# Two loads of a head in one place, layer norm in two halves, and a row tile in a weight buffer: a transformer layer on eight cores

## What was changed

K and V of a head are both loaded before tile 2 of the head two earlier. The sums of the last four tiles of layer norm move out of the attention loop to behind the casts of the first four; ScalarE squares four tiles, takes the root, and does the same for the other four, before it scales any. The eighth tile of rows lies in the second buffer of `w2` weights, whose load moves from before the shared expert into it. The wait for the row stores moves from before `mul(0)` to before `mul(6)`, where an arena tile is zeroed, and the sixteen zero stores are issued after that, from whole rows.

```diff
@@ SyncE
         def x1r(tt):
-            return ar(tt * H, H)
+            return ar(tt * H, H) if tt < 7 else wsbufs[1][:, 0:H]
...
-                    if idx == 0 and h + 2 < NH:
+                    if idx == 2 and h + 2 < NH:
                         load_k(h + 2)
-                    elif idx == 4 and h + 2 < NH:
                         load_v(h + 2)
...
-                for a in range(2 * CAP // 128):
-                    E.dma_start(out=d_y[a * 128:(a + 1) * 128, :].rearrange("p (k c) -> p k c", c=512),
-                                in_=ZERO.unsqueeze(1).to_broadcast([128, 4, 512])).then_inc(s_yz, 16)
                 E.wait_ge(s_addr, 1)
                 E.dma_start(out=d_yaddr, in_=scratch(1280, 512)[0:1, :].bitcast(I32)).then_inc(s_addrd, 16)
+                E.wait_ge(s_zero, 1)
+                for a in range(2 * CAP // 128):
+                    E.dma_start(out=d_y[a * 128:(a + 1) * 128, :], in_=xrow(3)).then_inc(s_yz, 16)
@@ GpSimd
-                for wj in range(2):
-                    load_w2(wj)
+                load_w2(0)
                 for j in range(11):
                     load_w13(j + 4)
+                    if j == 5:
+                        E.wait_ge(s_x1, 16 * NT)
+                        load_w2(1)
...
                     if j == 13:
                         E.wait_ge(s_list, 16)
                         E.wait_ge(s_x1, 16 * NT)
+                        E.wait_ge(s_yz, 16 * (2 * CAP // 128))
@@ VectorE, the attention loop
-                    if i - LAG - 1 >= STEPS - 8:
-                        E.drain()
-                        ln_sum(i - LAG - 1 - (STEPS - 8))
+                    if STEPS - 8 <= j < STEPS - 4:
+                        E.drain()
+                        ln_sum(j - STEPS + 8)
...
                 for g in range(2):
+                    if g == 1:
+                        for idx in range(4, 8):
+                            ln_sum(idx)
                     ln_stats(0, g)
@@ VectorE, the shared expert
-                E.wait_ge(s_x1, 16 * NT)
                 mul(0)
                 place()
                 for j in range(1, 11):
-                    if j == 4:
+                    if j == 6:
                         E.wait_ge(s_addrd, 16)
-                        E.wait_ge(s_yz, 16 * (2 * CAP // 128))
+                        E.wait_ge(s_x1, 16 * NT)
+                        E.memset(xrow(3), 0.0).then_inc(s_zero, 1)
                     mul(j)
@@ ScalarE
-                ln_squares(0)
+                ln_squares(0, 0)
+                ln_std(0, 0)
+                ln_squares(0, 1)
+                ln_std(0, 1)
                 for idx, tt in enumerate(SEQ):
-                    if idx % 4 == 0:
-                        ln_std(0, idx // 4)
                     E.wait_ge(s_cast, idx + 1)
```

More of the change, by code:

```diff
@@ L142, in build_program @@
         s_yz = sem("s_yz")
+        s_zero = sem("s_zero")
         s_addrd = sem("s_addrd")
@@ L183, in build_program @@
         XR0, CB0, H0 = 0, 8192, 14336
-        ZERO = ar(H0 + 10080, 512)
         GWS = ar(H0 + 11008, 256)
@@ L597, in _ @@
                 E.memset(tlist[:], 4095)
-                E.memset(ZERO, 0.0)
                 for i in range(3):
@@ L678, in ln_stats @@
                     E.drain()
+                for i in range(STEPS + LAG + 1):
+                    j = i - LAG - 1
+                    if i < STEPS:
+                        peak(i)
+                    if j >= 0:
+                        total(j)
+                    E.drain()
+                    if i < STEPS:
+                        shift(i)
+                    if j >= 0:
+                        add_out(j)
+                    if STEPS - 8 <= j < STEPS - 4:
+                        E.drain()
+                        ln_sum(j - STEPS + 8)
                 for g in range(2):
+                    if g == 1:
+                        for idx in range(4, 8):
+                            ln_sum(idx)
                     ln_stats(0, g)
@@ L898, in _, with ln_squares @@
                                      bias=stv[:, 8 + i % 8:9 + i % 8], scale=SCALE).then_inc(s_exp, 1)
-                def ln_squares(n):
-                    for idx, tt in enumerate(SEQ):
+                def ln_squares(n, g):
+                    for idx in range(4 * g, 4 * g + 4):
+                        tt = SEQ[idx]
                         if n == 0:
@@ L960, in _ @@
                                 turned(e + 1, turn_after(g, i))
-                ln_squares(1)
+                ln_squares(1, 0)
                 ln_std(1, 0)
+                ln_squares(1, 1)
                 ln_std(1, 1)
```

## The computation

```python
x = L0_attn_x                                   # (4, 2048, 2048) f32, 16 heads of 128
x = _layernorm(x + attention(x))                # causal, q = k = v = x
x = _layernorm(x + moe(x))                      # 16 experts, top 6, plus a shared expert

def attention(x):
    v = x.reshape(B, L, 16, 128).transpose(0, 2, 1, 3)
    scores = einsum('bhqd,bhkd->bhqk', v, v) / sqrt(128)
    p = softmax(where(causal, scores, -inf))
    return einsum('bhqk,bhkd->bhqd', p, v)

def moe(x):
    scores = softmax(x @ gate_w.T)
    topk_w, topk_ids = top_k(scores, 6)         # weights normalized
    out = sum over experts e of combine[:, e] * swiglu(x, w13[e], w2[e])
    return out + swiglu(x, sw13, sw2)
```

## Baseline

| what | value |
|---|---|
| time, median of 3 | 3030.63 us (lowest 3023.67) |
| profiled execution: its own time, span of its slowest core | 3027.78 us, 3026.0 us |
| TensorE matmul busy | 2476.3 us (82%) |
| VectorE, ScalarE, GpSimd busy | 1163.8, 707.2, 558.5 us |
| busy TensorE, its granted clock and the DMA engines over the span | rows below |

### One profiled run, no edit

One profiled execution on the slowest core, in us unless ns is written; L12 is line 12 of the kernel. 1 busy time (PEld: TensorE's weight loads), 2 busy tenths in 40 slices (PEclk: granted clock), 3 DMA queues, 4 the chain that ended last, 5 costly groups with the idle time before them and its releaser, 6 DMA issues. The chain is left out here.

```text
span 3026.0 us, 52434 instructions; the slowest of 8 cores (2992.5 to 3026.0 us)
## 1 busy us (share of the span) xinstructions
PE 2476.3 (82%) x22821; PEld 1703.4 (56%) x22869; DVE 1163.8 (38%) x1699; ACT 707.2 (23%) x1022; POOL 558.5 (18%) x611
## 2 busy tenths in 40 slices
PE   4666538999998989888898888988889898888990
PEld 2433314444447567565676657666576675757660
DVE  4777832120132243333424334343332433334246
ACT  2544530000001212212122121221212222121212
POOL 1111002400001121121312112121221211212101
PEclk7878769999999999999999999998999999999995
DMA  9999897434438999999989999899898998989853
GB/s 277 219 210 209 154 204 181 81 76 86 82 67 155 160 191 174 170 175 173 190 163 174 170 173 182 165 184 170 171 185 159 195 166 173 174 170 196 163 123 136
DMA packets 298984, 501.23 MB, mean 166 GB/s; under 512 B 206337, under 2 KB 244609, under 8 KB 258050
## 3 DMA queue, kind: packets, MB, share of 16 engines
q0 software_dynamic: 79344, 361.97, 66.3%
q1 hardware_dynamic: 218402, 135.44, 17.9%
q10 hardware_dynamic: 1008, 0.46, 0.1%
HBM read 799.67 MB, written 88.17 MB: 293 GB/s over the span
## 5 line engine op out<-in xcount | busy, mean ns | idle before, releaser
L515 PE MATMUL pb_big<-xt,wb 128*128 128x0 bf16 (+1 forms) x12672 | 1309.3, 268 | 201.5 <-DVE arena L807 69.5
L515 PEld LDWEIGHTS pb_big<-xt,wb 128*128 128x128 bf16 x12672 | 1037.7, 101 | 408.8 <-DVE arena L807 78.3
L530 PE MATMUL pb_big<-ws,arena 128*128 128x0 bf16 (+1 forms) x4224 | 572.3, 281 | 56.2 <-DVE arena L807 41.2
L807 DVE TENSOR_TENSOR arena<-sg,pb_big 128x512 bf16<-128x512 f32 x396 | 254.1, 683 | 774.5 <-PE pb_big L515 734.8
L931 ACT ACTIVATE sg<-pb_big 128x512 f32<-128x512 f32 x396 | 215.1, 595 | 1360.0 <-PE pb_big L515 1105.9
L530 PEld LDWEIGHTS pb_big<-ws,arena 128*128 128x128 bf16 x4224 | 269.8, 98 | 313.3 <-DVE arena L807 44.4
L833 DVE SCALAR_TENSOR_TENSOR stream<-arena,comb,stream 128x2048 f32<-128x2048 bf16 x128 | 300.3, 2349 | 320.2 <-DMA arena<-yrows,cidx 320.1
L530 PE MATMUL pb_small<-ws,arena 128*128 128x0 bf16 (+1 forms) x2112 | 291.1, 281 | 27.6 <-DVE arena L807 16.5
L326 POOL DMA_DIRECT2D wb<-w13t x176 | 98.1, 558 | 794.8 <-PE pb_big L515 787.9
L530 PEld LDWEIGHTS pb_small<-ws,arena 128*128 128x128 bf16 x2112 | 136.4, 98 | 155.3 <-DVE arena L807 17.8
L938 ACT ACTIVATE xt<-pbtB 128x1024 bf16<-128x1024 bf16 x128 | 131.2, 1025 | 377.7 <-PE pbtB L544 325.4
(11 more groups left out here) (111 smaller groups left out, 1123.9 us busy)
## 6 DMA issues: line engine op xcount, KB each, us to landing
wb<-w13t POOLq DMA_DIRECT2D x176, 1024.0 KB
ws<-w2t POOLq DMA_DIRECT2D x64, 1408.0 KB, 12.4
yrows<-arena SPq DMA_DIRECT2D x512, 128.0 KB, 4.3
wb<-sw13t POOLq DMA_DIRECT2D x22, 1024.0 KB
wb<-xk SPq DMA_DIRECT2D x16, 1024.0 KB, 6.3
wb<-xv SPq DMA_DIRECT2D x16, 1024.0 KB, 6.4
ws<-sw2t POOLq DMA_DIRECT2D x8, 1408.0 KB, 10.4
stream<-xmy SPq DMA_DIRECT2D x8, 1024.0 KB, 7.9
```

What stands on the lines that cost most here:

```text
L515: ins = E.matmul(dst, wbuf[:, part * 2048 + hc * 128: part * 2048 + (hc + 1) * 128], rhs, start=(hc == 0), stop=(hc == 15), skip_group_che ...
L530: ins = E.matmul(dst, ar(H0 + ici * 1024 + t * 128, 128), rhs, start=(ici == 0), stop=(ici == IC - 1), skip_group_check=True)
L807: ins = E.tensor_mul(hcol(k, half), sgs[half][:], pbs[2 + half][:, 0:512])
```

## Expected

The prediction took different limits for attention and layer norm, and TensorE from the shared expert to the end. It summed 26 + 2 + 9 = 37 us, so 2994 us, range 2965 to 3022.

## Timing with the edit

New time over old: 0.9897, so faster.

The changed kernel takes 3003.27 us (median of 8) where the kernel before takes 3030.86 (median of 8): 27.6 us less, ratio 0.9897 with a 95% interval of 0.9876 to 0.9918. In one of the eight executions before and in two of the eight after, the cores of a die ran at a lower granted clock; the ratio and the times of the experiments leave such executions out, and without them the two medians are 3030.7 and 3000.6 us, 30.1 us apart. The profiled execution took 3000.42 us; its slowest core is core 0 (2998.6 us). Core 5, which the earlier trace rows show, took 2992.9 us.

The account below looks back on a forecast made before the run.

Parts of the forecast that it names:

- The removed wait: Shared expert, first product: VectorE's 39.5 us wait for row stores goes, and with it TensorE's standstill; all 26 us expected.
- Layer norm: Before the gate: four sums of 2.29 us leave the path before the first casts, return behind them; 2 us arrive.
- Both loads in one place: Attention: putting a head's two loads side by side removes no bytes from the ring; 9 us counted, uncertain.
- gaps: Attention: each change between transposes and a load may cost time of its own; half of these would go.
- The feared starving of the transposes: Attention: 2 MB of loads in one piece outlast the transposes' buffers, 3 us a head, 42 us, ending at 3045 us.
- A shift carries through to the end: From the shared expert on: TensorE is the limit to the end, so all 26 us of the wait arrive.

## Looking back

### Why the prediction was nearly right

The prediction added up three gains ahead of the experts, 26 us for a wait, 2 us for layer norm and 9 us for the loads of attention, and took it that all 37 would arrive at the end. The three came in at 27.0, 2.1 and 9.2 us. What it had wrong is the end: of 38.4 us won, 29.8 were left there.

**The removed wait, put at 26 us: right, and the main cause.** Before, VectorE held its first product of the shared expert until the stores of all 1024 rows had landed, because the eighth row tile lay where that product writes, and TensorE stood still behind it for 26.1 us. The stretch that this touches goes from the first projection of the shared expert (`m1`) to its second projection (`m2`); with the change it is 27.0 us shorter. Further kernels were compared with a base, which is the kernel before with the experts' rows stored at fixed addresses. With the wait removed and only what belongs to it moved, the stretch fell from 183.2 to 155.8 us on six of eight cores, and the time by 28.5 us. With the wait alone put back into the changed kernel, the stretch went from 156.2 to 173.2 us and the time from 2997.4 to 3021.6 (on another chip, where the kernel before takes 5 us more). The excess over 26 us fits the clock. Core 5 of the kernel before, by windows: us, then busy time and instructions of TensorE's matmuls and weight loads, VectorE, ScalarE and GpSimd, granted clock, DMA share, GB/s.

```profile
428.60:435.60 7.00, 7.00 (x37) 3.00 (x33) 0.00 (x0) 0.00 (x0) 0.00 (x0) 1.00 1.03 190
435.60:461.60 26.00, 0.03 (x1) 0.00 (x0) 1.26 (x2) 0.00 (x0) 0.00 (x0) 0.56 1.01 223
461.60:466.60 5.00, 4.92 (x13) 1.85 (x14) 4.09 (x19) 1.09 (x2) 0.00 (x0) 0.55 1.09 385
466.60:480.60 14.00, 14.00 (x67) 6.37 (x65) 5.37 (x18) 1.09 (x2) 0.53 (x1) 1.00 1.12 273
```

In the 26 us pause the granted clock fell from 1.00 (2.4 GHz) towards 0.5 (1.2 GHz), and for 5 us after it TensorE did 13 matmuls, where at full clock it does 67 in 14 us: about 2 us more for the same matmuls. With the pause that makes 28 us, and on core 5 the stretch is 28.1 us shorter. The sum had left this out. It also spoke of the stores alone: with the wait put back but the zero fill and a weight load still late, 10 of the 27 us did not come back, as the stores then landed in 43 us instead of 53.

**Layer norm, put at 2 us: right.** Four sums were to leave the path before the first four casts, which would start about 8 us earlier, and come back behind them, so that only 2 us reach the gate. Counted from the last scores of attention, an event that these sums do not move, the first casts came after 28.2 us before and after 19.8 with the change, the second casts after 39.3 and 36.5, the gate after 53.2 and 51.1: 8.4, 2.8 and 2.1 us earlier. Counted from the last product with the values the gate seems to gain nothing (35.0 and 35.1 us), because that product itself waited for the sums on VectorE and comes 2.2 us earlier without them. All three kernels with the new order take 50.8 to 51.1 us from the last scores to the gate, all five without it 53.1 to 53.7.

**Both loads in one place, put at 9 us with half of the "gaps" saved: the size held, the mechanism only in part.** The prediction weighed that the queue saves nothing against a gap at each change between the transposes and a load, half of which would go. The last scores of attention came 9.2 us earlier; on the base with fixed stores it was 13.8 us, with the loads alone as with the whole change, so the 9 was partly luck. Two neighbouring loads do land sooner, in some 9 us against two of 6.4. But the same pair two tiles earlier, before tile 0 instead of tile 2, gained 0.6 us a head instead of 1.5. That the place counts was not in the prediction; what makes it count is open. The feared starving of the transposes, 3 us a head, did not come.

**"A shift carries through to the end": only part of it did.** The step that failed is this one, that TensorE is the limit from the shared expert to the end. On the mean of the cores 38.4 us were won at the start of the experts and 29.8 us at the end; the time fell by 30.1 us over the executions that the ratio counts. The stage between is 8.5 us longer. In the trace after, six of eight cores have a stretch in it with 147 to 158 us at a granted clock of 0.81, which no core had before. Core 0, three windows around its stretch, columns as above:

```profile
2260.00:2420.00 160.00, 135.60 (x1451) 101.06 (x1455) 54.75 (x64) 35.84 (x58) 29.56 (x34) 0.94 0.91 171
2420.00:2580.00 160.00, 151.59 (x1387) 112.86 (x1389) 53.58 (x61) 32.47 (x52) 33.60 (x39) 0.79 0.87 162
2580.00:2740.00 160.00, 136.96 (x1478) 108.81 (x1480) 60.96 (x67) 34.38 (x56) 34.17 (x39) 0.92 0.94 174
```

In the middle window TensorE was busy 152 us instead of some 136; in the other two it stood idle for some 24 of 160 us, so it is not the only limit of this stage. The windows cut the work at different places, so their numbers of matmuls do not give the loss; the experts do, as a core has the same tokens in both kernels. The two experts in which the stretch lies took 13.8, 5.3, 0.2, 9.4, 7.8 and 6.4 us longer than before on the six cores, 7.2 on the mean, where two neighbouring experts without a stretch differ by 0.4 us on the mean, with a standard deviation of 3.3. Over eight cores this is 5.4 of the 8.5 us. The other 3 us are open: between two kernels with fixed stores, neither with such a stretch, this stage differs by -15 to +37 us on single cores. The whole change on the base with fixed stores had no such stretch, and its experts' stage was still 5 us longer than that of its base; over the eight traces this stage spreads by about 21 us, 12 of them among kernels of the same stores. Whether the change brings such stretches, or any loss in this stage, is open.

The total was off by 9 us (2994 against 3003.27), inside the range. Some 7 of them are the 8.5 us lost behind, less the 1.4 that came on top of the 37; the rest lies between 3003.27 and the 3000.6 us of the executions that the ratio counts.

### What to carry to other kernels

A wait that hangs on where a buffer lies is worth looking for wherever an engine with much still to do stands idle once: here one row tile in the place of the first output cost 27 us, and the cure was another buffer; less traffic beside the transfer made up 10 of them at most. Work moved off a path comes back if something later needs it before the same event: count to the event that needs all tiles, not to the first one. Begin a stretch at an event that the change cannot move: from the last product with the values layer norm seemed to gain nothing, from the last scores it gained the 2 us foreseen. Measure a gain at the end of the stage that was changed and again at the end of the kernel; stages that were not touched can spread by as much as the difference.

### What the runs showed of the hardware

Loads of 1 MB between DMA transposes on one queue (100 to 300 us, means of the single cores): packets of 8 KB took 443 to 480 ns when a load stood alone (two kernels) and 377 to 397 ns when two stood together (three kernels). The median packet took 309 to 331 ns and 309 ns, so it is the slow packets that differ.

Storing 4 MB from eight row tiles took 53 us in the kernel before (407 to 460 us on core 5, the DMA engines at a share of 1.01 towards the end) and 43 us with less beside it.

The granted clock took a value besides 1.0 and 0.5: 0.8125 for 147 to 158 us on six cores in one of the eight profiles, at nearly the same times on cores 0 and 1, on 2 and 3, and on 4 and 5 (never on all four cores of a die at once), and for 15 us on two cores in another. The Trainium skill, "TensorE: Matmul & The Clock Gate", Part 1, names 13/16 of the full clock as a third state, that of a peak-current limiter; 13/16 is 0.8125, so the level agrees with this trace. No run here shows what set it off.
